# Second mixture sorted by expert: tiles of 128 chosen pairs in place of all tokens through every expert

## The diff under test

The tokens' two choices become (token, expert) pairs, sorted by expert on the chip. Quarters 0, 1 with 2, and 3 form three groups; a group's pairs are laid out by expert, each expert's share padded to whole tiles of 128, in 15, 23 and 15 tiles, 53 in all. From the choices, TensorE counts ranks and VectorE works out each pair's place and each tile's expert ("dispatch"); GpSimd scatters the tokens' rows by indirect DMA into a buffer in HBM, one DMA for 128 pairs. SyncE loads four sorted tiles at a time, and for each tile the weights of its expert (128 x 1028 float32 with the bias columns) by an expert number that it reads from SBUF, into one of four slots. A tile is one transpose, four float32 products of 128x128, four Silu and four more such products; VectorE takes four tiles' results out, SyncE stores them in HBM, GpSimd fetches each pair's row back by indirect DMA, and VectorE adds it times its gate ("combine"). The weights are packed in HBM during the attention, and the buffers of sorted rows are zeroed there. The split of W1, and the high and low parts of the tokens, fall away in this mixture. The work for the quarters ahead is ordered anew: OPENING between the recurrence's last iterations, ENDING between its end and the first tile, AMONG between tiles, CLOSING behind the last.

```diff
+    GROUPS = ((0,), (1, 2), (3,))
+
+    @staticmethod
+    def tiles(g):
+
+        return (len(Routed.GROUPS[g]) * 1024 + 8 * (P - 1)) // P
+
+    ENDING = (("rank", 0), ("dispatch", 0), ("mix", 1), ("gates", 0), ("twice", 2), ("into", 1), ("both", 2), ("bias", 0),
+              ("rows", 1), ("norm", 1), ("turn", 2), ("residual", 3), ("logits", 1), ("centre", 1), ("add", 3), ("mix", 2),
+              ("choose", 1), ("twice", 3), ("into", 2), ("both", 3), ("gates", 1), ("bias", 1), ("rows", 2))
+    AMONG = {(0, 0): (("norm", 2),), (0, 1): (("turn", 3),), (0, 2): (("logits", 2),), (0, 3): (("centre", 2),), (0, 4): (("choose", 2),),
+             (0, 5): (("rank", 1),), (0, 6): (("dispatch", 1),), (0, 7): (("mix", 3),), (0, 8): (("gates", 2),), (0, 9): (("into", 3),),
+             (0, 10): (("bias", 2),), (0, 11): (("rows", 3),), (0, 13): (("norm", 3),),
+             (1, 0): (("logits", 3),), (1, 1): (("centre", 3),), (1, 2): (("choose", 3),), (1, 4): (("rank", 2),), (1, 5): (("dispatch", 2),),
+             (1, 6): (("gates", 3),), (1, 7): (("fetch", 0),), (1, 8): (("bias", 3),), (1, 16): (("combine", 0),), (1, 17): (("after", 0),),
+             (1, 19): (("last", 0),),
+             (2, 2): (("fetch", 1),), (2, 3): (("fetch", 2),), (2, 9): (("combine", 1),), (2, 10): (("after", 1),), (2, 12): (("last", 1), ("combine", 2)),
+             (2, 13): (("after", 2),)}
+    CLOSING = (("last", 2), ("fetch", 3), ("combine", 3), ("after", 3), ("last", 3))
+    OPENING = (("turn", 0), ("mix", 0), ("norm", 0), ("logits", 0), ("turn", 1))
...
+    def sp_slot(self, sp, g, j):
+        u = self.first_tile(g) + j
+        wait(sp, self.second_mm, u - 3)
+        e = sp.value_load(self.mem.expert_of[0:1, g, j:j + 1], min_val=0, max_val=7)
+        sp.dma_start(self.slot[u % 4], self.mem.packed[bass.ds(e, 1), :, :].rearrange("o p f -> (o p) f")).then_inc(self.slot_in[u % 4], 16)
+
+    def sp_rows(self, sp, g, b):
+        n = self.first_bunch(g) + b
+        wait(sp, self.x_mm, n - 1)
+        of = self.bunch(g, b)
+        size = of.stop - of.start
+        sp.dma_start(self.x_rows[:, n % 2, 0:size].rearrange("p (t d) -> p t d", d=P),
+                     self.mem.sorted_x[g][of, :].rearrange("(t p) d -> p t d", p=P)).then_inc(self.rows_in[n % 2], 16)
+
+    def sp_store(self, sp, y_rows, g, b):
+        n = self.first_bunch(g) + b
+        of = self.bunch(g, b)
+        size = of.stop - of.start
+        sp.wait_ge(self.y_sb, n + 1)
+        sp.dma_start(self.mem.sorted_y[g][of, :].rearrange("(t p) d -> p t d", p=P),
+                     y_rows[:, n % 2, 0:size].rearrange("p (t d) -> p t d", d=P)).then_inc(self.rows_out[n % 2], 16)
...
+    def pe_rank(self, pe, g):
+
+        mem, n = self.mem, 4 * len(self.GROUPS[g])
+        upto, counts = self.ranks(g)
+        chosen = self.of_group(mem.sel, g)
+        pe.wait_ge(self.gates_ready, self.GROUPS[g][-1] + self.turn + 1)
+        wait(pe, self.six, self.six_at["rank", g])
+        pe.matmul(upto, mem.upto[:], chosen, start=True, stop=False)
+        for i in range(n - 1):
+            pe.matmul(upto[:, i + 1:n, :], mem.ones_square, chosen[:, i:i + 1, :].broadcast_to([P, n - 1 - i, 8]),
+                      start=False, stop=(i == n - 2))
+        for i in range(n):
+            last = pe.matmul(counts, mem.ones_square, chosen[:, i, :], start=(i == 0), stop=(i == n - 1))
+        last.then_inc(self.rank_mm, 1)
+
+    def pe_rows(self, pe, g, b):
+        n, count = self.first_bunch(g) + b, min(4, self.tiles(g) - 4 * b)
+        pe.wait_ge(self.rows_in[n % 2], 16 * (n // 2 + 1))
+        wait(pe, self.x_sb, n)
+        for u in range(count):
+            last = pe.transpose(self.ps[:, 3, u * P:(u + 1) * P], self.x_rows[:, n % 2, u * P:(u + 1) * P], self.mem.ident[:])
+        last.then_inc(self.x_mm, 1)
+
+    def pe_first(self, pe, g, j):
+        u, n = self.first_tile(g) + j, self.first_bunch(g) + j // 4
+        pe.wait_ge(self.slot_in[u % 4], 16 * (u // 4 + 1))
+        pe.wait_ge(self.x_sb, n + 1)
+        wait(pe, self.hid_sb, u - 1)
+        for c in range(4):
+            last = pe.matmul(self.ps[:, u % 2, c * P:(c + 1) * P], self.slot[u % 4][:, c * P:(c + 1) * P],
+                             self.xT[:, n % 2, (j % 4) * P:(j % 4 + 1) * P], start=True, stop=True)
+        last.then_inc(self.first_mm, 1)
+
+    def pe_second(self, pe, g, j):
+        u, n = self.first_tile(g) + j, self.first_bunch(g) + j // 4
+        pe.wait_ge(self.hid_sb, u + 1)
+        wait(pe, self.y_sb, n - 1)
+        for c in range(4):
+            last = pe.matmul(self.ps[:, 4 + n % 2, (j % 4) * P:(j % 4 + 1) * P], self.hid[:, u % 4, c, :],
+                             self.slot[u % 4][:, 512 + c * P:512 + (c + 1) * P], start=(c == 0), stop=(c == 3))
+        last.then_inc(self.second_mm, 1)
...
+    def act_hidden(self, a, g, j):
+        u = self.first_tile(g) + j
+        a.wait_ge(self.first_mm, u + 1)
+        wait(a, self.second_mm, u - 3)
+        for c in range(4):
+            last = a.activation(self.hid[:, u % 4, c, :], self.ps[:, u % 2, c * P:(c + 1) * P], self.func,
+                                bias=self.slot[u % 4][:, 1024 + c:1025 + c])
+        last.then_inc(self.hid_sb, 1)
...
+    def vector_xT(self, v, g, b):
+        n, of = self.first_bunch(g) + b, self.bunch(g, b)
+        size = of.stop - of.start
+        v.wait_ge(self.x_mm, n + 1)
+        last_use = self.last_tile_of(n - 2)
+        if last_use is not None:
+            v.wait_ge(self.first_mm, last_use + 1)
+        v.tensor_scalar(self.xT[:, n % 2, 0:size], self.ps[:, 3, 0:size], self.scaled[0], self.scaled[1],
+                        ALU.mult, ALU.add).then_inc(self.x_sb, 1)
...
+    def vector_y(self, v, y_rows, g, b):
+        n, of = self.first_bunch(g) + b, self.bunch(g, b)
+        size = of.stop - of.start
+        v.wait_ge(self.second_mm, self.last_tile_of(n) + 1)
+        wait(v, self.rows_out[n % 2], 16 * (n // 2))
+        v.tensor_copy(y_rows[:, n % 2, 0:size], self.ps[:, 4 + n % 2, 0:size]).then_inc(self.y_sb, 1)
...
+    def vector_dispatch(self, v, g):
+        v.wait_ge(self.rank_mm, g + 1)
+        link(v.tensor_tensor(full, counts.rearrange("p (e o) -> p e o", o=1).broadcast_to([P, 8, n]),
+                             mem.d_steps[:, 0:n].rearrange("p (o j) -> p o j", o=1).broadcast_to([P, 8, n]), ALU.is_gt))
+        link(v.tensor_reduce(tiles[:, 0:8], full, AX.X, ALU.add))
+        link(v.tensor_tensor_scan(ends[:, 0:8], mem.ones_square[:, 0:8], tiles[:, 0:8], 0.0, ALU.mult, ALU.add))
+        link(v.tensor_tensor(begins[:, 0:8], ends[:, 0:8], tiles[:, 0:8], ALU.subtract))
+        link(v.tensor_scalar(begins[:, 0:8], begins[:, 0:8], float(P), None, ALU.mult))
+        link(v.tensor_tensor(key, begins[:, 0:8].rearrange("p (o e) -> p o e", o=1).broadcast_to([P, n, 8]), upto, ALU.add))
+        v.sem_inc(self.six, 1)
+        link(v.tensor_tensor(key, key, chosen, ALU.mult))
+        link(v.tensor_reduce(places[:, 0:n], key, AX.X, ALU.max))
+        link(v.tensor_reduce(places_sum[:, 0:n], key, AX.X, ALU.add))
+        link(v.tensor_tensor(held[:, 0:n], places_sum[:, 0:n], places[:, 0:n], ALU.subtract))
+        link(v.tensor_scalar(of_rows[:, :, 0, :], by_quarter(places), -1.0, None, ALU.add))
+        link(v.tensor_scalar(of_rows[:, :, 1, :], by_quarter(held), -1.0, None, ALU.add))
+        v.sem_inc(self.placed, 1)
+        owners = large[:, 0:8 * T].rearrange("p (j e) -> p j e", e=8)
+        link(v.tensor_tensor(owners, ends[:, 0:8].rearrange("p (o e) -> p o e", o=1).broadcast_to([P, T, 8]),
+                             every[:, 0:T].rearrange("p (j o) -> p j o", o=1).broadcast_to([P, T, 8]), ALU.is_le))
+        link(v.tensor_reduce(held[:, 0:T], owners, AX.X, ALU.add))
+        link(v.tensor_scalar(mem.expert_of[:, g, 0:T], held[:, 0:T], 7.0, None, ALU.min))
+        v.sem_inc(self.named, 1)
+        for k, which in enumerate((ALU.is_equal, ALU.is_lt)):
+            link(v.tensor_tensor(work, key, top.broadcast_to([P, n, 8]), which))
+            link(v.tensor_tensor(work, work, gates, ALU.mult))
+            link(v.tensor_reduce(of_gates[:, :, k, :], work.rearrange("p (q t) e -> p q t e", t=4), AX.X, ALU.add))
...
+    def pool_scatter(self, gp, g):
+
+        mem = self.mem
+        gp.wait_ge(self.placed, g + 1)
+        gp.wait_ge(self.into.done, self.into.all_of(self.GROUPS[g][-1]))
+        if g == 0:
+            gp.wait_ge(mem.filled, 48)
+        for q in self.GROUPS[g]:
+            for u in range(4):
+                for k in range(2):
+                    gp.indirect_dma_start(mem.sorted_x[g][:], bass.IndirectOffsetOnAxis(ap=mem.places[:, q, 4 * k + u:4 * k + u + 1], axis=0),
+                                          self.rows[q][:, u, :], None).then_inc(self.scattered, 16)
+
+    def pool_fetch(self, gp, q):
+        mem, g = self.mem, self.group_of(q)
+        n = self.first_bunch(g + 1)
+        for i in range(2):
```

(172 more changed lines are left out.)

276 lines of the change are left out of this document (204 added, 72 removed).

## What the kernel has to compute

```python
# x: 2048 tokens of 128, float32; E = 8 experts, F = 512, TOP_K = 2
def _L1_ffn_ref(x, g1, be1, mix_w, mix_b, g2, be2, router_w, w1, b1, w2, b2):
    res = x
    n = layer_norm(x, g1, be1)
    x = res + n + (n @ mix_w + mix_b)
    res = x
    n = layer_norm(x, g2, be2)
    flat = n.reshape(-1, D)
    probs = jax.nn.softmax(flat @ router_w, axis=-1)
    topw, topi = jax.lax.top_k(probs, TOP_K)
    combine = jnp.sum(jax.nn.one_hot(topi, E, dtype=flat.dtype) * topw[..., None], axis=1)
    h = jax.nn.silu(jnp.einsum('td,edf->tef', flat, w1) + b1)
    y = jnp.einsum('tef,efd->ted', h, w2) + b2
    out = jnp.einsum('te,ted->td', combine, y)
    return res + out.reshape(B, S, D)
...
x = x + _layernorm(_L1_attn_ref(_layernorm(x)))      # the four Mamba-2 layers
x = x + _layernorm(_L1_ffn_ref(_layernorm(x)))       # the second mixture; then the output
```

## Baseline

| what | value |
|---|---|
| median of three runs | 1157.97 us (1157.52 to 1163.08) |
| the profiled execution | 1157.21 us, span 1155.5 us |
| TensorE busy | 1079.7 us (93%) |
| VectorE busy | 769.5 us (67%) |
| ScalarE busy | 653.2 us (57%) |
| GpSimd busy | 438.5 us (38%) |
| moved by DMA | 18.36 MB, mean 16 GB/s |
| mean granted TensorE clock | 0.975 of full speed |

### Its profile

How to read it: one execution, slowest core, us unless ns; L and a number is a source line. 1 busy time by engine, 2 the same in 40 slices (tenths; PEclk the granted TensorE clock), 3 DMA queues, 4 the chain that set the end, 5 groups by cost and what they waited for, 6 DMA issues and landing times.

```text
span 1155.5 us, 22509 instructions
## 1 busy us (share of the span) xinstructions
PE 1079.7 (93%) x7970; PEld 917.4 (79%) x7970; DVE 769.5 (67%) x2293; ACT 653.2 (57%) x1290; POOL 438.5 (38%) x479
## 2 busy tenths in 40 slices
PE   4899999995799999999999999999998789999996
PEld 4677777773799999998777888887886679999996
DVE  3777777773265645555888888888888755655544
ACT  3577777781244343455677667766765335354532
POOL 4455555563140321051553563464354251202000
PEclk9899999998799999999999999999999899999998
DMA  3200000001110000000000002000000020000000
GB/s 88 73 2 0 0 0 0 0 1 47 55 46 1 1 1 29 1 28 1 1 1 28 1 1 64 1 2 1 1 28 1 1 82 1 1 10 1 10 1 19
DMA packets 23641, 18.36 MB, mean 16 GB/s; under 512 B 3416, under 2 KB 22400, under 8 KB 23552
## 3 DMA queue, kind: packets, MB, share of 16 engines
q1 hardware_dynamic: 23552, 17.19, 5.0%
HBM read 16.13 MB, written 1.05 MB: 15 GB/s over the span
## 4 chain that ended last, share of the span: by engine, by line
PE 56%; DVE 8%; ACT 7%; issue 4%; POOL 1%; POOLq 0%; DVEq 0%; ACTq 0%
PE ps L598 18%; PE ps L588 5%; PE ps L590 5%; PE ps L589 5%; PE ps L1288 3%; PE ps L756 3%; PE ps L1290 3%; PE ps L1289 3%; DVE m_M L1495 2%; PE ps L1337 2%; PE ps L1264 2%; PE ps L1241 1%; ACT m_xn L1422 1%; ACT L1440 1%; ACT L1412 1%
## 5 line engine op out<-in xcount | busy, mean ns | idle before, releaser
L702 DVE SCALAR_TENSOR_TENSOR tokens_a<-ps,gates,tokens_a 128x128 f32<-128x128 f32 x512 | 144.2, 344 | 201.2 <-PE ps L598 200.6
L300 POOL TENSOR_TENSOR probs<-probs,rden 128x1024 f32<-128x1024 f32 x64 | 121.3, 1896 | 110.2 <-DVE rden L277 110.2
L458 POOL TENSOR_TENSOR norm<-norm,neg_half 128x4 f32<-128x4 f32 x28 | 28.5, 1018 | 315.7 <-DVE norm L454 315.7
L628 ACT ACTIVATE tokens_b<-ps,cols 128x512 f32<-128x512 f32 x128 | 81.1, 684 | 117.9 <-PE ps L590 117.8
L628 ACT ACTIVATE f_hidden<-ps,cols 128x512 f32<-128x512 f32 x128 | 81.1, 684 | 109.0 <-PE ps L590 109.0
L598 PEld LDWEIGHTS ps<-W,f_hidden 128*128 128x128 f32 x1024 | 124.8, 193 | 9.3 <-ACT f_hidden L628 4.4
L598 PE MATMUL ps<-W,f_hidden 128*128 128x128 f32 x1024 | 125.6, 276 | 3.6 <-DVE tokens_a L702 3.6
L598 PEld LDWEIGHTS ps<-W,tokens_b 128*128 128x128 f32 x1024 | 124.1, 192 | 5.1
L226 ACT ACTIVATE probs<-ps,nm 128x256 f32<-128x256 f32 x256 | 118.4, 482 | 11.9 <-DVE nm L269 11.9
L598 PE MATMUL ps<-W,tokens_b 128*128 128x128 f32 x1024 | 124.6, 275 | 0.0
L588 PE MATMUL ps<-high,W1h 128*128 128x512 f32 x256 | 112.5, 440 | 0.0
(11 more groups left out here) (246 smaller groups left out, 2472.7 us busy)
## 6 DMA issues: line engine op xcount, KB each, us to landing
W<-in_L_ffn_w_dram SPq DMA_DIRECT2D x64, 128.0 KB, 2.3
m_cw<-in_L_attn_conv_w_dram SPq DMA_DIRECT2D x4, 768.0 KB, 4.0
in_all<-in_L_attn_in_w_dram SPq DMA_DIRECT2D x1, 1288.0 KB, 7.1
x_all<-in_L_attn_X_dram SPq DMA_DIRECT2D x4, 256.0 KB, 3.8
out_dram<-x_all SPq DMA_DIRECT2D x3, 256.0 KB, 2.3
probs<-in_L_attn_Wq_dram SPq DMA_DIRECT2D x1, 512.0 KB, 5.1
Wpost<-in_L_attn_Wpost_dram SPq DMA_DIRECT2D x4, 128.0 KB, 5.5
out_all<-in_L_attn_out_w_dram SPq DMA_DIRECT2D x1, 512.0 KB, 8.3
```

Of the source, the lines that this page charges most:

```text
L300: g.tensor_tensor(slot, slot, rden[:, j1 % 4, :].rearrange("p (w o) -> p w o", o=1).broadcast_to([P, W, 256]), ALU.mult).then_inc(s["n_rea ...
L628: last = a.activation(self.hidden[:, k % 2, h, :], self.H[:, (k + self.flip) % 2, h, :], self.func, bias=self.bias_of(n, h))
L702: last = v.scalar_tensor_tensor(out=acc[:, t, :], in0=self.Y[:, j % 2, t * P:(t + 1) * P], scalar=self.gates(of)[:, t, gate:gate + 1], in1 ...
```

## Measured

The kernel now needs 2.0% more time.

The kernel became slower: 1182.52 us in the median (1180.35 to 1184.67) against 1157.74 us, a ratio of 1.0204 with a 95% interval of 1.0164 to 1.0243. The profiled execution took 1180.35 us with a span of 1178.6 us; TensorE was busy 1015.1 us (86%) in it, and its mean granted clock was 0.93. 60.86 MB moved in place of 18.36.

What follows compares the result with a forecast made beforehand. TensorE was taken to bound the second mixture: its 234 us become 117 + 10 + 8 + 38 + 8 + 12 + 18 = 211, so 1135 us, then 1128 us for cheaper streamed products; range 1085 to 1172 us.

Steps and rivals of the forecast that it cites:

- Four slots should hide most of it.: Second mixture's weight loads: 526 KB per tile take 2.2 us, as long as a tile's products, so mostly hidden.
- The prediction's own way to the other side: Weights, moved rows and single SyncE queue's waits set 3.5 us per tile: 60 us more, near 1190; slower had chance 0.15.
- Products: Second mixture: eight float32 products and a transpose for each of 53 tiles, at 0.245 us each, give 117 us.
- pieces: Work that still falls between the second mixture's tiles, some 40 products on TensorE: 10 us.
- half clock: After ENDING, TensorE's clock is at half because it was nearly idle: some 8 us more.
- the boundary behind group 0: Between groups 0 and 1: group 1's sixteen scatters, 1.02 us each, outlast group 0's tiles by some 12 us.
- The head: Before the first tile: 8 us of work between recurrence iterations, then ENDING's small VectorE operations and eight scatters, some 38 us.
- The pieces moved into the recurrence: Work ahead for quarters 1 and 2, partly between the recurrence's iterations where VectorE is busy: 8 us.
- The tail: Behind the last tile: store, eight fetches, landing and combine, some 18 us on top of the end before.
- The allowance: Products in a full stream cost somewhat less than 0.245 us, bringing the forecast from 1135 to 1128 us.

## Afterwards

### Why the prediction was wrong

The prediction was 1128 us in a range of 1085 to 1172 us, with a chance of 0.78 for faster; the kernel took 1182.5 us, 2.0% more than before. The direction failed.

**Main cause.** The fetches of weights, 526 KB for each of 53 tiles, cost 29.9 us: with weights fetched for the first four tiles only (the others then use wrong ones), the kernel took 1152.6 us in place of 1182.5, which is 0.4% faster than the kernel before and not 2% slower. They cost it mostly because they, and the sorted rows behind them in the same queue, are asked for too late: a slot is refilled two tiles before its use, and two tiles of products last 3.6 us (eight products take 1.78 us), while a load of weights takes 4.8 us and one of rows 5.6. With six slots and the rows asked for four tiles earlier, and every byte still moved, the kernel took 1162.7 us, 19.8 us less; six slots alone brought 1.9 us and earlier rows alone 4.6. Late requests hurt because the loads are long: with 64 KB fetched for a tile at the same late moment, a fetch landed in 1.9 us and the kernel took 1157.1 us in a single run.

**The step that failed.** "Four slots should hide most of it." The prediction compared rates (2.2 us for 526 KB against 2.2 us of products for a tile) and found them equal. Its sum left out how long before its use a load can start, and that rows, stores and weights share one queue, which it named only as the way to a slower kernel. Four slots sound like four tiles of lead. But a slot is free only when its tile's second products are done, which are issued behind the next tile's first, so two tiles remain. The prediction's own way to the other side (weights and moved rows set the pace, 60 us, 1190 us) was what happened, at half its size and through late requests more than through the rate, and it was given too small a chance.

**The stage of products, right in sum.** Products, pieces, half clock and the boundary behind group 0 were put at 117 + 10 + 8 + 12 = 147 us. With weights fetched for four tiles only the stage took 146.7 us. Part of this agreement is luck. In full stream a product cost 0.22 us where 0.245 was assumed, and eight with their transpose some 1.9 us, so that 53 tiles come to about 101 us by this estimate and not 117. Against that, the second boundary, 4.6 us in that run, was not in the sum, and some 29 us are left for pieces and half clock, where 18 were put. The boundary behind the first group had about the size that was put, 12.4 us in that run (8.2 before the group's last tile and 4.1 for the second group's first rows), but it came about another way. The prediction had the second group's sixteen scatters outlast the tiles. In the changed kernel GpSimd finished them at 1017.6 us, and the second group's rows were asked for only at 1026.9, behind the store of the first group's last tile; that tile had waited for the scatters too, because the norm of the last quarter, which TensorE transposes before that tile, needs one GpSimd operation that stood behind them.

**The head, wrong in its start.** The pieces moved into the recurrence were to cost 8 us, and the last residual came 8.0 us later (933.5 for 925.5 us). The work between it and the first tile was to take 38 us and took 41.3. But the prediction added both to 912 us, from where it took TensorE to be full with the mixture; from 910 to 915 us TensorE was 3.46 us busy of 5, and its first product for the mixture's experts came at 919.1. The recurrence's last residual began only at 925.5 us in that kernel, and the head stands behind it: 13.5 us that were left out.

**The tail, right.** 18 us were forecast on top of the old end, and 17.9 came. In the changed kernel's trace the end waits for the last store (2.1 us) and then for eight fetches of 1.26 us each, one behind the other, among others.

**The allowance.** 7 us were taken off the sum because products in a full stream would cost less than 0.245 us. They did cost less (0.22), but other terms of the stage cost more, as said above, and the stage came to the sum without the allowance. So 1128 + 7 + 13.5 + 3.3 + 29.9 = 1181.7 us, 0.8 us short of the measured time.

**Why the cut of products bought nothing even without the fetches.** 227 us of products became 147, 80 us less, but the head moved the first product back by 56 us and the tail added 18. Two pieces of this were tried. With plain DMAs in place of the 64 indirect ones 13.8 us came off (1168.7 us), in head, stage and tail alike, and 18.7 us where the weights had been taken away too (1134.0 us, 2.1% faster than before). Moving the work ahead out of the head and between the tiles of the first group made the first tile 19 us earlier and the kernel 9.7 us slower (1192.2 us): the second group's scatters then began 13.6 us later. The work ahead had been hidden under 57 us of products per quarter of the tokens (227 us for four); a quarter's share of the 53 tiles, some thirteen of 1.9 us, now lasts some 25 us, and the chain of norms, choice, ranks and scatters no longer fits under it. The half clock (0.50 of full speed from 915 to 970 us, and again 0.50 from 1030 to 1040 and 0.58 from 1100 to 1110 us, behind the two boundaries) was not measured by itself.

### What to carry to other kernels

A prefetch is sized by time, not by the number of its buffers: count how much work of the consumer lies between the moment a buffer comes free and its next use, and hold that against the landing time with all other traffic in the queue; a rate that just fits is not enough. Where two streams share one queue, lengthening the lead of one may only move the wait to the other (here 1.9 and 4.6 us gained alone, 19.8 together), so a change that brings nothing does not prove a limit of the rate. And work that is cut from the busy engine leaves uncovered whatever it had hidden: add up the chain of preparation per group before counting the cut as gain. Look also at what stands behind a long train on the same engine: here one GpSimd operation of 1.1 us behind sixteen scatters held TensorE for 5.5 us.

### What the runs showed of the hardware

The mean busy share of the DMA engines is a poor measure of what they have left. They were 0.92 busy at 290 GB/s in the changed kernel, which I took for a limit, and moved 355 GB/s at 0.99 when the loads were asked for earlier. The Trainium skill, in "Perfetto Trace Analysis" under "Identifying the Most-Contended Engine", says that occupancy misleads for DMA because there are 16 engines; these two stretches agree that it misleads (0.07 more of the share went with 65 GB/s more), the reason they do not show. The Trainium skill also gives, in "DMA: Bandwidth & Descriptors" under "Where 436 GB/s comes from", about 358 GB/s as a core's limit at HBM. The 355 GB/s lie just under it, but the measurement does not bear it out as a ceiling here, where one core ran: from 1066 to 1084 us the same execution moved 365 GB/s, loads and stores together.

An indirect DMA of 128 rows of 512 bytes occupied GpSimd for about 0.96 us and was followed by 0.30 us without work, in both directions, in the trains of eight and sixteen: 1.26 us each, where the prediction had put 1.02.
